# The start of a two-pass graph-convolution kernel: input loads, first statistics, extra matrix products and the order on VectorE

## The edit

The loads of the ring's slots 2 and 3 are issued only when the first batch has landed. In VectorE's iteration 0 the Newton step of group 0 goes ahead of the statistics of group 1, and in ScalarE's iteration 1 the root goes behind the second ReLU. In VectorE's iteration 4 the first two unit vectors go ahead of the statistics of group 5. TensorE gets 24 products of zeros, which add nothing to the Gram banks, in iterations 2 to 4: three behind each sum of squares in iterations 2 and 3, then four and eight in iteration 4.

```diff
             for j in range(G):
                 sp.dma_start(x_ring[:, 0, j], x[j]).then_inc(x_first[j], 16)
-            for slot in range(1, NS):
+            load(1, 1)
+            sp.wait_ge(x_first[0], 16)
+            for slot in range(2, NS):
                 load(slot, slot)
...
+                second = i == 1
                 if new:
                     relu(0)
-                if i < NG + LEAD:
-                    act.wait_ge(power_ready, q + 1)
-                    nc.scalar.activation(root[:, i % 2], power[:, q], ACT.Sqrt).then_inc(root_ready, 1)
+                if i < NG + LEAD and not second:
+                    take_root()
                 if new:
                     square(0)
                     relu(1)
+                if second:
+                    take_root()
...
-                if i + 1 < NG:
+                first, units_first = i == 0, i == LEAD + 1
+                if units_first:
+                    unit_vectors(0)
+                    unit_vectors(1)
+                if not first and i + 1 < NG:
                     bn_stats(q + 1, i + 1, 0)
                 if live:
                     dve.wait_ge(root_ready, q + 1)
                     newton[0]()
-                if i + 1 < NG:
+                if not first and i + 1 < NG:
                     bn_stats(q + 1, i + 1, 1).then_inc(stats_ready, 1)
...
+                if first:
+                    for j in range(G):
+                        last = bn_stats(q + 1, i + 1, j)
+                    last.then_inc(stats_ready, 1)
+                    dve.wait_ge(stats_ready, q + 2)
                 if i + 1 < NG:
                     for j in range(G):
                         last = nc.vector.bn_aggr(mean_var[:, (i + 1) % 4, j], stats[:, (i + 1) % 2, j])
...
                 for j in range(G):
                     if 0 <= i - 2 < NG:
                         sum_squares(j)
+                    if i < 5:
+                        add_zeros(8 if i == 4 and j == 1 else 4 if i == 4 else 3)
                     if 0 <= i - 5 < NG:
                         gram_step((q - 5) * G + j, i - 5 == NG - 1 and j == G - 1)
...
+            def add_zeros(count):
+                for k in range(count):
+                    nc.tensor.matmul(gram[k % 3][:], zeros[:, 0:P], zeros[:], start=False, stop=False,
+                                     skip_group_check=True)
```

More of the change, by code:

```diff
@@ L384, in first_half, with take_root @@
                 new, old = 0 <= i - 1 < NG, 0 <= i - 4 < NG
+                def take_root():
+                    act.wait_ge(power_ready, q + 1)
+                    nc.scalar.activation(root[:, i % 2], power[:, q], ACT.Sqrt).then_inc(root_ready, 1)
+                second = i == 1
                 if new:
                     relu(0)
-                if i < NG + LEAD:
-                    act.wait_ge(power_ready, q + 1)
-                    nc.scalar.activation(root[:, i % 2], power[:, q], ACT.Sqrt).then_inc(root_ready, 1)
+                if i < NG + LEAD and not second:
+                    take_root()
                 if new:
@@ L542, in first_half @@
                     newton[1]()
-                if i >= LEAD + 1:
+                if i > LEAD + 1:
                     unit_vectors(0)
```

## The computation

```python
def reference(x, adj, L0_gnn_bias):
    h = jnp.maximum(_layernorm(x, axis=-1), 0.0)       # mean and variance over the 512 nodes
    xn = jnp.transpose(h, (2, 0, 1))                   # 512 nodes x 64 x 128
    N, B, L = xn.shape
    x_norm = xn / jnp.maximum(jnp.linalg.norm(xn, axis=-1, keepdims=True), 1e-12)
    mean_sim = jnp.einsum('nbl,mbl->nm', x_norm, x_norm) / B
    k = max(int(N * 0.3), 1)
    mask = ...                                         # the k largest of each row, without itself
    A = jnp.where(mask, mean_sim, 0)
    deg = A.sum(axis=0)
    dinv = jnp.where(deg > 0, jax.lax.rsqrt(deg), 0)
    An = dinv[:, None] * A * dinv[None, :]
    out = jnp.einsum('sd,sbl->dbl', An, jnp.einsum('nbl,lo->nbo', xn, adj)) + bias
    return x + transpose(out)
```

## Baseline

| | |
|---|---|
| time, median of 3 runs | 371.32 us (371.11 to 373.5) |
| the profiled execution | 372.7 us, span 370.9 us |
| TensorE busy | 350.4 us, 94% of the span |
| VectorE, ScalarE, GpSimd busy | 66%, 64%, 58% |
| granted TensorE clock, mean | 0.999 |
| the chain that ended last | TensorE 91%, ScalarE 3%, DMA 3%, VectorE 2% |

### Profiler output for the unedited kernel

The page is one execution under the profiler, slowest core; times in us unless marked ns, Lnnn a source line. Parts: engine busy times, 40 slices in busy tenths (PEclk is TensorE's granted clock), DMA queues, the critical chain, the costliest instruction groups (busy, mean ns, idle before and its releaser), DMA issues.

```text
span 370.9 us, 11057 instructions
## 1 busy us (share of the span) xinstructions
PE 350.4 (94%) x3266; PEld 234.5 (63%) x3266; DVE 244.7 (66%) x699; ACT 238.8 (64%) x402; POOL 214.8 (58%) x205
## 2 busy tenths in 40 slices
PE   2289999999999999999999999999999999999997
PEld 0268888887878788899997444444444444444444
DVE  4888888888888855799947455454545545455442
ACT  1999999988989894388879534444344443444440
POOL 0589999999999998310303545344443534444330
PEclk9999999999999999999999999999999999999999
DMA  6353344333343106000000365666655676657633
GB/s 230 117 171 117 114 127 153 116 113 117 126 153 113 57 2 227 2 2 3 4 4 2 113 204 195 193 201 226 197 197 186 212 226 180 207 181 224 223 116 113
DMA packets 26594, 50.64 MB, mean 137 GB/s; under 512 B 1744, under 2 KB 2128, under 8 KB 26576
## 3 DMA queue, kind: packets, MB, share of 16 engines
q1 hardware_dynamic: 26576, 50.40, 41.5%
HBM read 33.62 MB, written 16.78 MB: 136 GB/s over the span
## 4 chain that ended last, share of the span: by engine, by line
PE 91%; ACT 3%; DMA 3%; DVE 2%; issue 0%; SPq 0%; DVEq 0%
PE gram L1016 11%; PE gram L1017 11%; PE gram L1018 11%; PE gram L918 10%; PE bank L882 8%; PE gram L923 6%; PE gram L925 6%; PE cross L920 4%; PE own_bank L1017 4%; PE own_bank L1018 4%; PE own_bank L1016 4%; DMA x_ring<-in_x_dram 3%; PE bank L948 2%; PE bank L947 2%; PE bank L946 2%; PE small L901 2%
## 5 line engine op out<-in xcount | busy, mean ns | idle before, releaser
L340 POOL TENSOR_TENSOR parts<-wide,parts 128x512 f32 x64 | 74.1, 1160 | 100.7 <-ACT parts L418 100.7
L418 ACT ACTIVATE parts<-wide 128x512 f32 (+1 forms) x64 | 40.5, 633 | 84.4 <-DVE wide L826 84.4
L837 DVE SCALAR_TENSOR_TENSOR h_ring<-gram,out_scale,x_ring 128x512 f32<-128x512 f32 x48 | 36.1, 751 | 63.4 <-PE gram L1018 61.0
L320 POOL TENSOR_TENSOR parts<-wide,parts 128x512 f32 (+1 forms) x64 | 75.4, 1181 | 4.3 <-ACT parts L381 4.3
L918 PE MATMUL gram<-parts 128*128 (+4 forms) x256 | 76.5, 300 | 0.0
L315 POOL TENSOR_TENSOR squares_lo<-squares 128x512 f16<-128x512 f32 x64 | 68.0, 1062 | 11.9 <-ACT squares L375 11.9
L1016 PE MATMUL gram<-an_hi,parts 128*128 128x512 f16 x192 | 72.8, 379 | 0.5 <-ACT parts L414 0.5
L1017 PE MATMUL gram<-an_hi,parts 128*128 128x512 f16 x192 | 72.8, 379 | 0.0
L1018 PE MATMUL gram<-an_lo,parts 128*128 128x512 f16 x192 | 72.8, 379 | 0.0
L920 PE MATMUL cross<-parts 128*128 (+1 forms) x256 | 56.1, 219 | 0.0
L367 ACT ACTIVATE h_ring<-x_ring,shift,inv 128x512 f32<-128x512 f32 x64 | 51.1, 799 | 4.4 <-DVE shift L556 4.4
(11 more groups left out here) (157 smaller groups left out, 687.5 us busy)
## 6 DMA issues: line engine op xcount, KB each, us to landing
x_ring<-in_x_dram SPq DMA_DIRECT2D x63, 512.0 KB, 4.0
out_dram<-h_ring SPq DMA_DIRECT2D x31, 512.0 KB, 3.0
x_ring<-in_x_dram SPq DMA_DIRECT2D x2, 256.0 KB, 2.8
out_dram<-h_ring SPq DMA_DIRECT2D x1, 256.0 KB, 2.0
out_dram<-h_ring SPq DMA_DIRECT2D x2, 128.0 KB, 1.7
w<-in_adj_dram SPq DMA_DIRECT2D x1, 64.0 KB, 5.9
bias_t<-in_L_gnn_bias_dram SPq DMA_DIRECT2D x1, 0.5 KB, 7.1
```

The source lines that it names most:

```text
L320: nc.gpsimd.tensor_tensor(parts[:, b, 1, :], wide[:, k], parts[:, b, 0, :], ALU.subtract).then_inc(lo_ready, 1)
L340: nc.gpsimd.tensor_tensor(parts[:, b, 1, :], wide[:, k], parts[:, b, 0, :], ALU.subtract).then_inc(xw_lo, 1)
```

## Expected

The prediction took GpSimd to bound the first stage; its first low part would start 2.5 us earlier, of which 2.4 us were counted, with nothing for the zeros, giving 368.9 us, range 367.3 to 370.4.

## Measured

The kernel needs nearly the same time, 0.31% less.

The changed kernel takes 371.15 us (median of 15 runs, 369.75 to 371.68) beside 371.63 us before (371.02 to 373.5). The ratio is 0.9969, 95% interval 0.9955 to 0.9982: about 1.2 us faster, within 1%, half of the forecast 2.4 us. Runs of one program lie up to about 3 us apart, so the ratio, which uses all of them, says more than the two medians; the profiled execution of the changed kernel is the longest of its fifteen, four of which took 369.75 to 369.87 us.

What follows compares the result with a forecast made beforehand.

Steps and rivals of the forecast that it cites:

- The pacemaker: First stage: GpSimd sets the pace, twelve batches of 2.12 us each; the later stages, held by TensorE, only move with it.
- the prediction's other case: First stage: TensorE sets the pace instead of GpSimd, and the gain is 4 to 5 us; no chance given.
- The first ReLU: ScalarE's start-up: with group 0's Newton step first, about 1.1 us, the first ReLU starts near 6.7 us instead of 9.95.
- Group 1's ReLU: ScalarE's start-up: group 1's ReLU at 10.8 us instead of 12.69, 1.9 us earlier, after giving back part of the gain.
- the first step: Newton step of group 0 put first on VectorE: group 1's ReLU 1.9 us earlier.
- The first low part: GpSimd's first low part starts 2.5 us earlier than 21.60 us.
- Putting the unit vectors ahead: VectorE, ahead of group 5's statistics: removes a further wait for a load, about 0.6 us.
- The step that failed: GpSimd's start: what counts is how much earlier the first low part starts; 2.5 us, of which 2.4 us counted.
- The zeros: TensorE's zeros bring full clock early and save about 2 us there; counted as nothing because GpSimd sets the pace.
- The feared way to a slower time: TensorE, iteration 4: twelve zeros at low clock last 5 us, next spread near 23.2 instead of 21.75 us; end about 372.5 us.

## Afterwards

### Why the prediction was right in direction and wrong in size

**What the gain is.** The change is about 1.2 us faster (0.9969, interval 0.9955 to 0.9982), and the main cause is the order of VectorE's first iteration: group 0's Newton step no longer stands behind statistics that wait for group 1's load. The kernel before with that order alone ran at 0.9966 of the time before (0.9952 to 0.9979). The held-back loads, the products of zeros and the earlier unit vectors together added nothing to it that the times show. The direction and the class, within 1%, were forecast; the size was not: 2.4 us were forecast and 1.2 came, and 371.15 us lies above the range of 367.3 to 370.4.

**The pacemaker: right.** The prediction said that GpSimd sets the pace of the first stage and that the later stages only move with it. From the third low part on GpSimd is packed (24.88 to 46.03 us for ten more batches, 2.12 us each). Although the profile's chain of waits runs through TensorE there, TensorE's lead did not count: its third spread came 2.14 us earlier than before (25.52 instead of 27.66 us), the first product of the projection only 1.01 us. From GpSimd's third low part to that product all eight profiles, of the two kernels, of five variants and of the kernel before once more, took 126.8 to 126.9 us, once GpSimd's idle time before its fifth low part (0.34 to 0.68 us in three of them) is taken off. From there to the end it is 218.2 us in every profile. So the prediction's other case, that TensorE sets the pace and the gain is 4 to 5 us, falls.

**The first ReLU: right. Group 1's: too much by a fifth.** The Newton step was put at 1.1 us and the first ReLU at 6.7 us; it started at 6.72. Group 1's ReLU was put 1.9 us earlier and came 1.55 us earlier, because VectorE waited 0.66 us for group 2's load, a wait that the sum put at nothing. In the six profiles with the Newton step first (the change and five variants of it), one of the first two loads behind group 0's kept VectorE waiting 0.6 to 1.0 us in four and not at all in two, so the first step is worth 1.0 to 2.0 us by execution, measured at group 1's shift, the VectorE operation that frees group 1's ReLU.

**The first low part: 2.04 us instead of 2.5.** It came 0.46 us later than forecast, most of it by the load just told. Putting the unit vectors ahead did nearly what was forecast for them at this point: measured from group 1's ReLU, the first low part came 0.49 us sooner (19.56 - 11.14 against 21.60 - 12.69 us), for 0.6 us.

**The step that failed: that the start of the first low part is what counts.** GpSimd's first low part moved by 2.04 us, its third by only 0.95 us. So of the 2.5 us forecast, 0.46 us were missing at the first low part and 1.09 us more at the third. The prediction took the stream behind the first low part as packed, because it was so before. In fact it was packed only as long as VectorE and ScalarE delivered the next group in time, and the new order broke that. VectorE works in order: with the unit vectors of group 0 first, it stood idle for 1.38 us until 18.13 us, waiting for TensorE's spread, and group 5's statistics and group 4's Newton step stood behind them. The 0.56 us of waiting for group 5's load, which the move was to remove, were exchanged for that. GpSimd then waited 0.43 us for the squares of group 4 and 0.57 us for the next high part. With the unit vectors put back, and everything else as changed, both idle times are gone, and from group 1's shift to the first product of the projection it took 140.11 us instead of 140.72: in these two profiles the change pays 0.6 us for its 0.4 us at the first low part. The idle time before the third low part, 0.57 or 0.58 us, was there in all three profiles with the unit vectors first and in none of the five with them behind, so it goes with the order. Even with the unit vectors put back the ratio to before is 0.9958, about 1.6 us and not 2.4.

**The zeros: neither free nor without gain.** The prediction counted nothing for them. In the changed kernel the six of iteration 3 ran at the low clock and put the first spread off from 16.10 to 17.03 us, which made VectorE's wait longer. Without the zeros the spread came at 16.19 us, and the third low part 0.5 us earlier, but the second spread took 1.96 us, the Gram products behind it were slow, and GpSimd's fifth low part waited 0.68 us. In all, the time from group 1's shift to the projection was 0.2 us longer without them. With the unit vectors in their old place it was 140.11 us with zeros and 140.04 without, in one profile each; yet timed in the same rounds that kernel ran 370.31 us in the median with zeros and 371.20 without. A wait at the fifth low part (0.34 to 0.68 us) was there in three of the five profiles without zeros and in none of the three with them, which can be part of this gain; the rest of it is open.

**The feared way to a slower time** was that the last twelve zeros run at the low clock and put the second spread off to 23.2 us. The eight of them that stand right in front of it went at the high clock, 0.215 us each (19.68 to 21.40 us), and the second spread started at 21.40 us. (As a sum this case comes to 372.8 us, 371.32 and the 1.45 us from 21.75 to 23.2, where the prediction has about 372.5.)

**What stays open.** Why the first loads land at different times. The kernel before waited until 7.82 us for group 1's load in two profiles; with the loads issued in the same way that wait ended at 7.21 us in one variant, and in another the load was there at 6.46 us. Runs of the kernel before lay between 370.4 and 373.8 us, and since all profiles have 218.2 us behind the first stage, what the profiled executions differ by lies in the first stage. What holding the loads back is worth could not be told from this: with the loads at once the ratio was 0.9977 (0.9958 to 0.9995). Nor do the times alone separate the kernel with the unit vectors put back (0.9958, 0.9941 to 0.9974) from the change, which was not timed together with it; that verdict rests on the traces.

### What to carry to other kernels

When a start-up is shortened, follow the engine that sets the pace past its first instruction: ask whether the second and third still arrive in time, and what an engine working in order holds up if the new first operation has to wait. An operation is worth moving ahead of others only where its input is sure to be there; here the Newton step's was (root ready at 5.63 us), the unit vectors' was not (1.38 us of waiting). And the whole length of a wait for a load is not the gain of removing it: behind the 2.49 us of the kernel before, a wait of 0.62 to 1.04 us for one of the first loads stood in four of the six profiles without it.

### What was not expected of the hardware

The step of TensorE's clock is seen in the spacing of like products, not in the granted clock of a stretch. The windows of the changed kernel (start:end, us, TensorE busy and count, granted clock, DMA share, GB/s) show 1.00 throughout:

```profile
8.00:12.00 4.00, 2.54 (x22) 1.00 0.75 238
12.00:16.00 4.00, 2.54 (x22) 1.00 0.34 96
16.00:20.00 4.00, 4.00 (x33) 1.00 0.46 170
20.00:24.00 4.00, 4.00 (x42) 1.00 0.39 134
```

Yet three products of 512 columns take 1.24 us from 9.67 to 10.91 us, 0.413 us each (512 columns at 1.2 GHz are 0.427 us), and eight take 1.72 us from 19.68 to 21.40, 0.215 us each, the level of 2.4 GHz. The Trainium skill, "TensorE: Matmul & The Clock Gate", Part 1, gives 426.7 and 215.7 ns from start to start for such products at the two levels; the trace agrees on both, within 4%.

The moment of the rise differs between executions. With the unit vectors put back, and with the loads issued at once, TensorE's program is that of the changed kernel, and in both profiles its zeros of iteration 2 began at 9.54 and 11.03 us and a pause of 0.88 us came before iteration 3. Yet the zeros of iteration 3 were fast in the first:

```profile
11.03 1.44 PE L951 MATMUL gram<-zeros 128*128 128x512 f16 x3
...
13.57 0.81 PE L951 MATMUL gram<-zeros 128*128 128x512 f16 x3
```

and slow in the second, as in the profile of the changed kernel:

```profile
11.03 1.44 PE L949 MATMUL gram<-zeros 128*128 128x512 f16 x3
...
13.58 1.44 PE L949 MATMUL gram<-zeros 128*128 128x512 f16 x3
```

The same page of the Trainium skill calls the number of slow products "run-variable", and the two traces agree: in iterations 2 and 3 six slow products of zeros in the one, twelve in the other.
